# The passage from q/k/v to attention: last maxima units and q products in another order, finer waits, and an earlier load of the Exp table

**Profiler page.** One profiled execution on the slowest core, in us unless ns is written; L12 is line 12 of the kernel. 1 busy time (PEld: TensorE's weight loads), 2 busy tenths in 40 slices (PEclk: granted clock), 3 DMA queues, 4 the chain that ended last, 5 costly groups with the idle time before them and its releaser, 6 DMA issues. The chain is left out here.

```text
span 1355.1 us, 23475 instructions; the slowest of 8 cores (1343.1 to 1355.1 us)
## 1 busy us (share of the span) xinstructions
PE 1297.0 (96%) x7832; PEld 1245.4 (92%) x7832; DVE 1041.5 (77%) x1991; ACT 996.7 (74%) x1497; POOL 509.3 (38%) x509
## 2 busy tenths in 40 slices
PE   7989998999999999999999999999998996999998
PEld 7989997999999999999999999999988996999988
DVE  7965775888888888888888888888875794555465
ACT  8855454888888888888888888888863694555432
POOL 0013323555555555555555555555564000000000
PEclk9998999999999999999999999999999898899989
DMA  6526875500501402303204005000218763101011
GB/s 178 148 69 211 275 249 189 108 5 6 111 5 20 96 8 36 80 5 67 48 6 95 20 6 111 5 8 5 75 43 240 198 175 75 31 23 35 1 36 53
DMA packets 114007, 106.86 MB, mean 79 GB/s; under 512 B 50108, under 2 KB 105386, under 8 KB 111872
## 3 DMA queue, kind: packets, MB, share of 16 engines
q1 hardware_dynamic: 113888, 105.36, 30.4%
HBM read 65.45 MB, written 37.16 MB: 76 GB/s over the span
## 5 line engine op out<-in xcount | busy, mean ns | idle before, releaser
L1362 POOL TENSOR_TENSOR a_e_lo<-a_e_full,a_e_hi 128x384 fp32r<-128x384 f32 x432 | 447.0, 1035 | 326.6 <-ACT a_e_hi L1383 323.8
L1478 DVE TENSOR_REDUCE a_mx_part<-acc 128x2 f32<-128x768 f32 x418 | 400.3, 958 | 103.2 <-PE acc L1623 93.6
L1405 ACT ACTIVATE a_e_full<-acc 128x768 f32<-128x768 f32 x432 | 350.5, 811 | 80.8 <-PE acc L1653 76.3
L1383 ACT ACTIVATE a_e_hi<-a_e_full 128x768 fp32r<-128x768 f32 x427 | 358.2, 839 | 1.5 <-issue 1.5
L1464 DVE TENSOR_TENSOR a_e_lo<-a_e_full,a_e_hi 128x384 fp32r<-128x384 f32 x432 | 252.4, 585 | 3.8 <-ACT a_e_hi L1383 3.8
L1668 PE MATMUL acc<-a_e_hi,a_v 128*97 128x384 f32 x864 | 228.3, 345 | 2.0 <-DVE a_e_lo L1464 2.0
L1668 PE MATMUL acc<-a_e_lo,a_v 128*97 128x384 f32 x864 | 220.6, 336 | 0.0
L1668 PEld LDWEIGHTS acc<-a_e_lo,a_v 128*97 128x97 f32 x864 | 140.0, 162 | 10.7
L1653 PE MATMUL acc<-h_q,h_k_hi 97*128 97x384 f32 x432 | 146.4, 339 | 3.1 <-DMA h_q<-a_mx_row 1.7
L1653 PE MATMUL acc<-a_q,w_hi 97*128 97x384 f32 x432 | 146.1, 338 | 1.0 <-DMA a_q<-a_mx_row 1.0
L1653 PE MATMUL acc<-h_q,h_k_lo 97*128 97x384 f32 x432 | 145.4, 336 | 0.0
(11 more groups left out here) (177 smaller groups left out, 2175.1 us busy)
## 6 DMA issues: line engine op xcount, KB each, us to landing
v<-n_v SPq DMA_DIRECT2D x6, 1152.0 KB, 6.2
a_v<-v SPq DMA_DIRECT2D x8, 864.0 KB, 16.5
local<-c_res SPq DMA_DIRECT2D x20, 315.0 KB
c_tap_raw<-in_taps SPq DMA_DIRECT2D x21, 265.8 KB
n_xc<-in_x SPq DMA_DIRECT2D x6, 576.0 KB, 6.3
n_lc<-local SPq DMA_DIRECT2D x6, 576.0 KB, 6.8
k_hi<-n_k_hi SPq DMA_DIRECT2D x6, 576.0 KB, 4.6
k_lo<-n_k_lo SPq DMA_DIRECT2D x6, 576.0 KB, 5.6
```

The costliest lines, as they stand in the source:

```text
L1362: pool.tensor_tensor(e_lo[:, e, 1], e_full[:, e, 1], f32(e_hi[:, e, 1]), ALU.subtract).then_inc(lo_pool, 1)
L1383: act.activation(e_hi[:, slot(par, n)], e_full[:, slot(par, n)], ACT.Copy).then_inc(e_hi_made, 1)
L1405: act.activation(e_full[:, slot(par, n)], ps_s[:, n % 2, :, 0:CHUNK], ACT.Exp, scale=float(HD) ** -0.5).then_inc(e_made, 1)
L1478: dve.tensor_reduce(mx_part[:, par, t, 2 * pair:2 * pair + 2], max_bank(h, u), AX.X, ALU.max).then_inc(mx_red[u % 2], 1)
```

**Starting point.**

| | before |
|---|---|
| time, median of 3 runs (all) | 1356.15 us (1355.42, 1356.15, 1460.49) |
| profiled execution: its time | 1356.78 us |
| span of its slowest core (6) | 1355.1 us |
| spans of the 8 cores | 1343.1 to 1355.1 us |
| mean granted TensorE clock of each core | 0.977 to 0.986 of full |
| busy over the span: PE, DVE, ACT, POOL | 96%, 77%, 74%, 38% |
| where the change acts | about 217 to 231 us from the span's start |

**Computes.**

```python
local = conv7x7_depthwise(x) * inv + shift                 # batch norm folded
x_norm = layernorm(x_flat)
q, k, v = split_heads(x_norm @ qkv_w.T + qkv_b)
q = q + layernorm(local_flat)
attn = softmax(q @ k.T * 48 ** -0.5)
x = x_flat + (attn @ v) @ proj_w.T + proj_b
# then: depthwise 7x7, layernorm, w1, gelu, global response norm, w2, residual
```

**Modification.** Three places. TensorE: the first of the last four maxima units stands ahead of the wait for ScalarE's last normalised local tiles (`l_full_made`), the first q product stands behind that unit, and units after the tenth wait for one reduction less (`i - (i > EARLY)`; each still waits for the reduction that frees its banks). VectorE: q's first sum stands behind the first unit's reduction instead of the second's. ScalarE: the dummy Exp that loads the function table stands ahead of the last chunk's first rounding of q instead of behind the whole loop.

```diff
--- before.py
+++ after.py
@@ -923,7 +923,7 @@
                 v_low(s, 2)
         last(q_sum)
 
-    def scalar(act, row):
+    def scalar(act, row, exp_ready):
         act.wait_ge(eps_made, 1)
         def deviation(u):
             act.wait_ge(stats, u * 2 * NT + 2 * NT)
@@ -959,6 +959,8 @@
                 for t in range(CT):
                     if z == S - 1 and t == CT - 1:
                         row()
+                    if z == S - 1 and t == 0:
+                        exp_ready()
                     act.wait_ge(out_taken, z * OUTS + Q0 + t + 1)
                     act.activation(q_hi[:, z % 2, t], q_full[:, z % 2, t], ACT.Copy).then_inc(q_hi_made, 1)
             if 0 <= s < S:
@@ -1418,8 +1420,7 @@
                     if main and n - TURN_LAG in FOLD_AT:
                         row_of_maxima(h, FOLD_AT[n - TURN_LAG])
 
-            qkv.scalar(act, lambda: row_of_maxima(0, 0))
-            act.activation(exp_out[:], qkv.eps[:], ACT.Exp)
+            qkv.scalar(act, lambda: row_of_maxima(0, 0), lambda: act.activation(exp_out[:], qkv.eps[:], ACT.Exp))
             act.wait_ge(head.v_stored, nb * NCH * 16)
             act.wait_ge(head.k_copied, nb * NCH * head.COPY_K)
             act.wait_ge(head.k_stored, nb * NCH * head.STORE_K)
@@ -1555,8 +1556,8 @@
                     early_maxima(EARLY + i, t, 2, banks)
                     if i == 2:
                         fold(0, 0, 0)
-                    if i:
-                        q_sum(qkv.chunks - 1, i - 1)
+                    if i != 1:
+                        q_sum(qkv.chunks - 1, (i + 1) // 2)
 
             qkv.vector(dve, unit, last)
             dve.wait_ge(head.v_stored, nb * NCH * 16)
@@ -1628,7 +1629,7 @@
 
                 pe.wait_ge(head.k_copied, (2 * pair + 2) * head.COPY_K)
                 pe.wait_ge(head.q_copied, (t // TC + 1) * head.COPY_Q)
-                at_least(pe, early_red, i)
+                at_least(pe, early_red, i - (i > EARLY))
                 for half in range(2):
                     k0 = (2 * pair + half) * CHUNK
                     last = pe.matmul(acc[:, banks[half], 0:CHUNK], q[0][0:MROW, t * P:(t + 1) * P], k_hi[0][0:MROW, k0:k0 + CHUNK],
@@ -1744,10 +1745,10 @@
             def last_part(q_out):
 
                 pe.wait_ge(qkv.normed, 2 * qkv.chunks * TC)
+                early_maxima(EARLY, 0, 2, LAST_UNITS[0][1])
+                q_out(0)
                 pe.wait_ge(qkv.l_full_made, qkv.chunks * CT)
-                early_maxima(EARLY, 0, 2, LAST_UNITS[0][1])
                 early_maxima(EARLY + 1, 1, 2, LAST_UNITS[1][1])
-                q_out(0)
                 early_maxima(EARLY + 2, 2, 2, LAST_UNITS[2][1])
                 q_out(1)
                 early_maxima(EARLY + 3, 3, 2, LAST_UNITS[3][1])
```

**Effect.** New time over old: 0.9977, so close to no change.

| | before | after |
|---|---|---|
| median of all runs beside each other (20 each) | 1355.16 us | 1354.00 us |
| ratio after/before, 95% interval | | 0.9977, 0.9968 to 0.9987 |
| profiled execution: its time, span of its slowest core | 1356.78, 1355.1 us | 1352.36, 1350.7 us |
| spans of the 8 cores | 1343.1 to 1355.1 us | 1341.5 to 1350.7 us |
| mean of these eight spans | 1349.0 us | 1345.9 us |

The ratio is 0.23% under 1, about 3.1 us, clear of the noise. Behind such a mean stands its standard error in brackets.

A forecast was written before the change was run, and what follows sets the result against it. Attention's start was held bound by a chain of reductions, fold, transpose and row of maxima; first scores moving from 229.54 to 226.4 gains 3.1 us, passed on by TensorE-paced attention: 1353.1 us, range 1350.6 to 1356.0.

The forecast's parts named there:

- The waits: TensorE between loop and attention: idles of 1.34 us before the first last maxima unit and 1.14 before the second go.
- The slow matmuls: q product between loop and attention: three matmuls take 1.16 us instead of 0.69, about 0.47 us lost on each of three groups.
- The size of the gain in the passage: Last transposes to first scores: 3.1 us gained; at most 3.9 us leaves TensorE's path.
- The layout: Timeline from the first unit at 217.5: two reductions done 222.7, fold and transpose 223.3, row 224.2, first scores 226.4.
- The table load: ScalarE's 1.28 us load ended 0.1 us ahead of the first Exp; unmoved it would bind, by itself it gives little.
- The way to the other side: Slow matmuls only move into attention's first scores and products, costing 2 to 3 us; kernel at 1356.5 us or slightly above.
- Passing the gain on: Attention behind the passage is paced by TensorE, 96% busy, so what is gained at its start passes to the end.

**Why the prediction held, and where its steps missed.**

The main cause of the 3.1 us: TensorE no longer waits twice between the q/k/v loop and attention, and its matmuls there no longer run at half rate. From the end of the loop's last transposes to attention's first scores, the passage, a core took 10.5 us where it ran at full clock and 12.0 us where it did not; it takes 7.8 on every core. The forecast was 1353.1 us, 3.1 under the time before; the ratio came to 0.9977 (0.9968 to 0.9987), which is 1353.0. That it came so near is in part luck. The core that the prediction was worked out on gained 4.28 us in the passage and not 3.1; three of the eight gained only 2.7, and some cores lost 2.7 again behind the passage.

- **The waits.** The prediction took away 1.34 us before the first of the last maxima units and 1.14 us before the second. Both are gone. With the finer waits alone in the old order the passage took 8.78 us; with the new order (and the early table load) and the old waits 10.80, no better than the 10.53 of before. So the finer waits carry it, 1.75 us. The moved q product adds 0.98: with the finer waits alone TensorE still idled 0.93 us behind the first unit, and the product fills that.
- **The slow matmuls.** The prediction counted three groups at 1.16 instead of 0.69 us, 1.4 us together, as a cost that came with TensorE's idling. With matmuls that nobody reads put into the idle stretches, and every wait as long as before, no group in the passage was slow, and it took 10.5 us on all cores that ran at full clock. The cost was 1.5 us on most of the cores that had it, and 2.8 on three cores with the table load alone moved (13.3 against 10.5). Idling alone does not bring it: with the new order and the old waits the idle stretches were 1.34 and 1.42 us, and no core was slow in the passage.
- **The size of the gain in the passage: mis-sized.** The layout put the first scores at 226.4 on a core where they came at 225.26, a gain of 4.28 us instead of 3.1, and more than the 3.9 us that it held for the most that could leave TensorE's path. It started the first unit at 217.5, and it started at 217.22, 0.24 us before the transposes end. It added up three groups of 0.69 us to 2.07 for a q product, but these rows overlap: the groups start at 217.66, 218.18 and 218.72 and the next unit at 219.25, so the product takes 1.6. These two make 0.7 of the 1.1 us; the two reductions, 1.81 us together, give some 0.2 more. The rest is a link that the prediction had wrong. It gave 1.5 us to the fold and the transpose between the last reduction and the row of maxima, which took 1.20, and the row did not wait for the transpose (222.15, 0.27 us long): ScalarE makes it behind its second rounding of q (222.66), and that waits for q's second sum, which stands behind the fold on VectorE.
- **The table load: wrong.** The prediction held that it ended just ahead of the first Exp and would become the limit once the scores came earlier. It held the first Exp back before the change already: that came 1.45 us behind the first scores, and 1.05 with the load alone moved. And it would not have grown with the change, for the rounding of q that it stands behind moved earlier by as much as the scores did. With the load left where it was and the rest of the change made, the first Exp came 1.44 us behind the first scores instead of 1.06, but 24 us on, at the fold of the first head's third chunk, the work was at the same place (23.76 and 23.75 us). With the load alone moved, the ratio was 1.0007 (0.9973 to 1.0042) and the mean span of the cores 1349.2 us against 1348.9. The Exp is not what paces the first steps; the move is worth nothing that these runs can show. The Trainium skill, page "ScalarE: Activation LUTs", section "What ACT_TABLE_LOAD costs", gives 1283 ns for the load and 2.66 us for a switch with its drain. The load agrees (1.28 us); of a drain the trace shows nothing, for the load began 0.02 us behind the rounding and the Exp followed it directly, so that the switch cost 1.3 us here.
- **The way to the other side: it happened, on a part of the cores.** The prediction named it: the slow spell is only moved, into the first scores and products, at 2 to 3 us. It was there on 2 of 8 cores in one run of the change and on 3 of 8 in another, at 2.7 us each (26.5 instead of 23.75 us from the first scores to the third chunk's fold). That gives back 5 x 2.7 / 16 = 0.8 us in the mean, not the whole. Before the change one core of the first profile had a shorter one there (25.38 us).
- **Passing the gain on.** It passed. From that fold to the start of attention's last product a core took 751.6 to 756.1 us before and 751.6 to 755.6 after, and the rest 340.0 to 345.7 and 341.9 to 345.9. In the first two profiles the mean passage fell by 11.46 - 7.80 = 3.66 us, the stretch from the first scores to that fold grew by 0.46, and the mean span of the cores fell by 3.1. In runs side by side on one chip the mean span fell by 3.7 us (1349.1 to 1345.4, standard errors 0.15 and 0.2); over 16 profiled cores with the waits and the order of before and 16 with the change, the two stretches account for 3.3 of it (35.7 to 32.4). The kernel's time is that of its slowest core. Which core that is, is also settled by when it reaches the passage (214.9 to 217.9 us before, 214.9 to 220.3 after) and by spells elsewhere, so a change of 3 us in all cores shows in it with a scatter of its own size.

Left open, first: how the kernel's gain divides between the waits and the slow matmuls. In the passage it is 2.7 us on every core for the waits and the order, and 1.4 in the mean for the slow matmuls (11.9 to 10.5). But with the unread matmuls alone, every wait kept, the mean span of the cores fell by 2.2 us, while the two stretches account for only 0.5 of that; with the order and the finer waits, on the same chip, it fell by 3.5.

Left open, second: what brings the slow spell on at one core and not at its neighbour with the same instructions and the same idle stretches. The Trainium skill, page "TensorE: Matmul & The Clock Gate", section "What's actually happening", says that the array's default is the slow level and that activity releases it. These runs agree as far as the filled idle stretches go: they kept the clock at 1.00 in the passage on the six cores that were not at 0.81 there. Of the spell behind the passage no run here shows the cause.

**What to carry to other kernels.**

Where engines take turns between two stages, read the idle time before each instruction together with what it truly needs: two waits of 1.34 and 1.14 us, each for a thing that the waiting instruction did not use, were worth more than the new order (1.75 against 0.98 us), and the new order paid only once they were gone. Follow the chain to the last engine that handles the result: what stands ahead of it in that engine's own order can be what it waits for. Price a group of matmuls by the start of the next group, not by the sum of their lengths. And read a gap in TensorE twice, once for its own length and once for the matmuls behind it that may run at half rate; on an eight-core kernel count the cores that do, for in the next run it can be others (here cores 0 and 4, then 1, 4 and 5).

**What the runs showed of the hardware that was not expected.**

- The slow spell comes in very different sizes. In the passage its missing clock was worth 1.7 us of time (length times the share not granted) on nine cores and 3.4 on three, all in the two kernels with the waits and the order of before; in the first steps of attention 5.1 us on 17 cores of six profiles, 1.7 once. With 1.7 us of it the q product takes 1.5 us more, and with 5.1 the first head is 2.7 us later.
- It is not set by the length of the idle stretches alone: with stretches of 1.34 and 1.42 us, two maxima units and a q product between them, no core of eight had it in the passage; with 1.34 and 1.14 us and one maxima unit between them, 12 of 16 cores had it.
- What TensorE did just before the clock fell was not alike. Before the change, on core 6, it was busy 0.58 of 1.60 us at a clock of 1.00, and the clock of the next 1.60 us was 0.58. After it, on core 0, it was busy the whole 1.90 us from the first scores on at 1.00, behind 1.27 us of idle time, and the clock of the next 2.00 us was 0.58.
